# A causal mask made by matrix products: its two factors in float32r instead of bf16

**Profile.** One profiled execution on the slowest core, in us unless ns is written; L12 is line 12 of the kernel. 1 busy time (PEld: TensorE's weight loads), 2 busy tenths in 40 slices (PEclk: granted clock), 3 DMA queues, 4 the chain that ended last, 5 costly groups with the idle time before them and its releaser, 6 DMA issues.

```text
span 1992.4 us, 31450 instructions
## 1 busy us (share of the span) xinstructions
PE 1833.5 (92%) x11944; PEld 1043.4 (52%) x11960; DVE 1354.5 (68%) x1826; ACT 1096.6 (55%) x2066; POOL 301.3 (15%) x246
## 2 busy tenths in 40 slices
PE   6988999999999999996988999999999997999998
PEld 5773333333333333333654555555555545888886
DVE  6878888888888888834665677777777711333333
ACT  3321777777777777773331466666666643333332
POOL 4433000000000000001112253000000002334433
PEclk9995999999999999998997799999999967999999
DMA  6594344344334444002788774747364301112110
GB/s 235 201 286 78 46 60 62 50 60 61 49 49 59 60 60 62 18 10 68 262 257 243 113 111 67 93 76 97 55 92 58 57 7 46 43 49 77 42 43 22
DMA packets 176570, 173.43 MB, mean 87 GB/s; under 512 B 80076, under 2 KB 132828, under 8 KB 174396
## 3 DMA queue, kind: packets, MB, share of 16 engines
q1 hardware_dynamic: 172860, 164.09, 42.1%
q0 software_dynamic: 1648, 5.13, 1.0%
q10 hardware_dynamic: 1936, 2.50, 0.4%
HBM read 98.85 MB, written 71.30 MB: 85 GB/s over the span
## 4 chain that ended last, share of the span: by engine, by line
PE 52%; issue 24%; DVE 7%; ACT 6%; DMA 4%; POOL 4%; SPq 1%; POOLq 0%; DVEq 0%; ACTq 0%
PE a_o_ps L905 13%; PE a_s L880 11%; ACT a_p L749 6%; PE g_up_ps L1735 5%; PE a_ring L856 5%; PE g_down_ps L1774 5%; PE g_gate_ps L1735 4%; PE r_pair_ps L534 4%; DVE rmax L779 3%; PE f_row_ps L1346 2%; PE r_v_ps L521 1%; DMA g_whole<-in_w_gate 1%; DMA k_scr<-f_parts 1%; PE g_t_ps L1744 1%; PE f_unit_ps L1372 1%
## 5 line engine op out<-in xcount | busy, mean ns | idle before, releaser
L779 DVE TENSOR_REDUCE rmax<-a_ring 128x1 f32<-128x1024 f32 (+6 forms) x864 | 957.3, 1142 | 207.7 <-PE a_ring L827 127.9
L749 ACT ACTIVATE a_p<-a_s 128x512 f32<-128x512 f32 (+1 forms) x1632 | 847.8, 593 | 384.7 <-PE a_s L880 350.7
L905 PE MATMUL a_o_ps<-a_p,v 128*32 128x512 f32 (+3 forms) x3584 | 440.2, 571 | 0.8 <-ACT a_p L749 0.7
L856 PE MATMUL a_ring<-k,q 62*128 62x512 f32 (+3 forms) x896 | 353.4, 470 | 26.5 <-DVE rmax L779 24.6
L880 PE MATMUL a_s<-q,k 64*128 64x512 f32 (+3 forms) x1132 | 348.4, 400 | 17.0 <-ACT a_p L749 8.2
L856 PE MATMUL a_ring<-a_k,a_q 62*128 62x512 f32 (+3 forms) x896 | 328.5, 437 | 19.6 <-DVE rmax L779 17.6
L880 PE MATMUL a_s<-a_q,a_k 64*128 64x512 f32 (+3 forms) x1044 | 315.9, 396 | 17.1 <-ACT a_p L749 11.3
L880 PEld LDWEIGHTS a_s<-q,k 64*128 64x128 f32 x1132 | 177.4, 190 | 207.1 <-ACT a_p L749 178.9
L880 PEld LDWEIGHTS a_s<-a_q,a_k 64*128 64x128 f32 x1044 | 164.2, 192 | 180.2 <-ACT a_p L749 155.1
L856 PEld LDWEIGHTS a_ring<-k,q 62*128 62x128 f32 x896 | 157.9, 203 | 70.4 <-DVE rmax L779 55.1
L856 PEld LDWEIGHTS a_ring<-a_k,a_q 62*128 62x128 f32 x896 | 144.7, 184 | 44.6 <-DVE rmax L779 29.5
(11 more groups left out here) (177 smaller groups left out, 2308.8 us busy)
## 6 DMA issues: line engine op xcount, KB each, us to landing
v<-v_scr SPq DMA_DIRECT2D x64, 256.0 KB, 12.6
q<-q_scr SPq DMA_DIRECT2D x108, 128.0 KB, 7.2
k<-k_scr SPq DMA_DIRECT2D x54, 256.0 KB, 9.1
a_q<-q_scr SPq DMA_DIRECT2D x96, 128.0 KB, 7.3
a_k<-k_scr SPq DMA_DIRECT2D x48, 256.0 KB, 9.3
v_scr<-r_v SPq DMA_DIRECT2D x8, 1024.0 KB, 4.6
q_scr<-r_parts SPq DMA_DIRECT2D x16, 512.0 KB, 4.5
k_scr<-r_parts SPq DMA_DIRECT2D x16, 512.0 KB, 3.5
```

The lines of the kernel that those rows point to most:

```text
L749: nc.scalar.activation(probs[j % 2][:, h:h + heads, lo:hi], s_ps[n % SB][:, 0:heads * (hi - lo)].rearrange("p (n w) -> p n w", n=heads), A ...
L779: nc.vector.tensor_reduce(out, scores, AX.X, ALU.max).then_inc(ring_free, 1)
L856: last = nc.tensor.matmul(ps[:, bank, at:at + hi - lo], q[rows, qt // CT, h + i, qt % CT * P:(qt % CT + 1) * P], k[rows, h + i, lo:hi], st ...
L905: last = nc.tensor.matmul(o_ps[h * VW:(h + 1) * VW, lo:CH], va[g % VSETS][:, kt, h, :], probs[j % 2][:, h, lo:CH], start=kt == 0, stop=kt ...
```

**Starting point.**

- median of 3 runs: 1987.51 us (1981.42 to 1988.18)
- profiled execution, its own time: 1994.35 us
- its span in the trace: 1992.4 us
- PE busy: 1833.5 us, 92%
- PEld (weight loads) busy: 1043.4 us, 52%
- DVE / ACT / POOL busy: 68% / 55% / 15%
- share of the chain that ended last: PE 52%, issue 24%, DVE 7%, ACT 6%, DMA 4%
- causal attention, mask products: from 1074.2 to about 1645 us of the span

**Task.**

```python
q, k, v = (x @ Wq.T), (x @ Wk.T), (x @ Wv.T)      # 16 heads of 16 columns, S = 1024
scores = einsum('bhqd,bhkd->bhqk', q, k) / sqrt(16)
causal = tril(ones((S, S)))
scores = where(causal, scores, finfo.min)
probs  = softmax(scores)
out    = einsum('bhqk,bhkd->bqhd', probs, v) @ Wo.T
```

**Modification.** The identity, `pick`, the causal pattern and the two `masks` are declared float32r (four bytes) instead of bf16 (two). GpSimd writes them and the DMA copies them through a float32 view. The products, their order and their number stay.

```diff
-        p.pick = p.sb("pick", [P, 2, P], BF16)
-        p.masks = [p.sb(f"mask{n}", [P, 2, P], BF16) for n in range(2)]
+        p.pick = p.sb("pick", [P, 2, P], F32R)
+        p.masks = [p.sb(f"mask{n}", [P, 2, P], F32R) for n in range(2)]
...
-                p.ident_bf = p.sb("ident_bf", [P, P], BF16, early)
-                p.causal = p.sb("causal", [P, 2, P], BF16, early)
+                p.ident_r = p.sb("ident_r", [P, P], F32R, early)
+                p.causal = p.sb("causal", [P, 2, P], F32R, early)
...
-        nc.gpsimd.memset(p.ident_bf[:], 0.0).then_inc(p.constants_set, 1)
-        nc.gpsimd.memset(p.causal[:], 0.0).then_inc(p.constants_set, 1)
+        nc.gpsimd.memset(p.ident_r[:].bitcast(F32), 0.0).then_inc(p.constants_set, 1)
+        nc.gpsimd.memset(p.causal[:].bitcast(F32), 0.0).then_inc(p.constants_set, 1)
...
-                sp.dma_start(p.pick[to, half, :], p.ident_bf[of, :]).then_inc(p.masks_in, 16)
+                sp.dma_start(p.pick[to, half, :].bitcast(F32), p.ident_r[of, :].bitcast(F32)).then_inc(p.masks_in, 16)
                 for form in range(2):
-                    sp.dma_start(p.masks[form][to, half, :], p.causal[of, form, :]).then_inc(p.masks_in, 16)
+                    sp.dma_start(p.masks[form][to, half, :].bitcast(F32), p.causal[of, form, :].bitcast(F32)).then_inc(p.masks_in, 16)
```

More of the change, by code:

```diff
@@ L164, in _ @@
         nc.gpsimd.memset(p.ident[:], 0.0).then_inc(p.constants_set, 1)
-        nc.gpsimd.memset(p.ident_bf[:], 0.0).then_inc(p.constants_set, 1)
-        nc.gpsimd.memset(p.causal[:], 0.0).then_inc(p.constants_set, 1)
+        nc.gpsimd.memset(p.ident_r[:].bitcast(F32), 0.0).then_inc(p.constants_set, 1)
+        nc.gpsimd.memset(p.causal[:].bitcast(F32), 0.0).then_inc(p.constants_set, 1)
         nc.gpsimd.memset(p.ones[:], 1.0).then_inc(p.constants_set, 1)
         pool.wait_ge(p.constants_set, 6)
-        for m, made in ((p.ident, p.ident_made), (p.ident_bf, shaped)):
-            nc.gpsimd.affine_select(out=m[:], in_=m[:], compare_op=ALU.not_equal, fill=1.0, base=0,
+        for m, made in ((p.ident[:], p.ident_made), (p.ident_r[:].bitcast(F32), shaped)):
+            nc.gpsimd.affine_select(out=m, in_=m, compare_op=ALU.not_equal, fill=1.0, base=0,
                                     pattern=[[-1, P]], channel_multiplier=1).then_inc(made, 1)
         for form, step in ((0, -1), (1, 1)):
-            nc.gpsimd.affine_select(out=p.causal[:, form, :], in_=p.causal[:, form, :], compare_op=ALU.is_ge, fill=MASKED, base=0,
+            nc.gpsimd.affine_select(out=p.causal[:, form, :].bitcast(F32), in_=p.causal[:, form, :].bitcast(F32), compare_op=ALU.is_ge, fill=MASKED, base=0,
                                     pattern=[[step, P]], channel_multiplier=-step).then_inc(shaped, 1)
```

**Estimate beforehand.** TensorE was taken to bound the causal attention. 448 narrow pairs at 0.10 us more made 45 us, half counted as 22 us, with wide masks free and constants negligible, giving 2008 us, range 1975 to 2036 us.

**Effect.** The kernel now needs 1.1% more time.

The changed kernel took 2013.18 us, median of 4 runs (2001.10 to 2015.59), against 1984.47 us before. The recorded ratio is 1.0111, with a 95% interval of 1.0076 to 1.0146: about 22 us slower, and the change is clear of noise. The profiled execution took 2012.95 us, its span is 2011.1 us. From the first to the last mask product the trace has 1076.0 to 1665.4 us, 589.4 us, where it had 1074.2 to 1645.0 us, 570.8 us; so 18.6 of the 18.7 us by which the spans differ lie between the first and the last mask product. Both of these stretches have a mean granted clock of 0.93, so the clock explains next to none of it.

What follows compares the result with a forecast made beforehand.

Steps and rivals of the forecast that it cites:

- TensorE sets the pace in the causal attention: Causal attention, about 550 us: TensorE busy 93% at full clock, so time taken or given in its queue mostly shows.
- The wide masks, 512 and 256 columns for the exponentials: Mask products on the exponentials' tiles: should cost what they did, as float32r score products that wide keep a similar pace.
- A narrow pair: Ring masks of 128 and 64 columns: 0.10 us more for each of 448 pairs, 45 us if all exposed.
- the 0.20 us that was forecast: Time of a narrow float32r mask pair on the ring, bound by its loads, against 0.10 us in bf16.
- Half of 0.10 us: Overlap of the two streams on different array rows: half of the narrow pairs' 45 us counted, 22 us.
- the sum of 22 us: Whole forecast slowdown in the causal attention: half the narrow pairs' 45 us, with nothing for the wide masks.
- The larger constants: Early GpSimd writes and DMA copies of the float32r constants: well under a microsecond.
- The strongest way to the other side: 592 mask calls save 0.04 us each without changes of kind: 24 us back, near 1965 us; faster by over 0.5%: 0.22.

**Why the prediction held, and where its steps missed.**

The change makes the kernel about 22 us slower by the recorded ratio of 1.0111 (medians 2013.18 against 1984.47 us), because in float32r each of the 1184 mask products brings a load of the stationary operand that takes 0.19 to 0.20 us where the bf16 load took 0.10 us, and TensorE, which paces the causal attention, no longer hides it all. The products for the tiles of the exponentials and those for the ring, whose tiles VectorE takes its row maxima from, are two streams that take turns on TensorE's queue. Two float32r loads for the same stream start 0.11 us apart, two bf16 ones 0.01 us, and a wide pair of masks (512 and 256 columns) is late by that: its second product starts 0.34 us after the first and no longer 0.23 us. For the narrow masks a third mask product, by zeros, on each of 448 ring tiles shows it at the full clock: a tile of 256 columns takes 0.33 instead of 0.30 us with the third product in bf16, 0.46 instead of 0.35 us in float32r, and 0.45 us when that product has 8 columns instead of 64. With 64 more columns on the second mask product, and no load more, it stays at 0.34 us, and the kernel at the changed kernel's ratio (1.0115 against 1.0111). No run separates the load from a fixed cost that a float32r product might have beside it, as every product here has its own load.

The Trainium skill, TensorE: Matmul & The Clock Gate, section "Weight-path perf modes — Fast Weight Load (FWL) and DoubleRow", says that the fast weight load is on for 128 weights of a kind other than FP32 and is measured at about twice the speed. The trace agrees with the factor of two, if float32r is taken to count as FP32: 99 ns for `pick` in bf16, 198 ns in float32r, for the same 64 by 128.

- TensorE sets the pace in the causal attention, so its lost time shows: right. Of 18.7 us by which the profiled spans differ, 18.6 us lie between the first and the last mask product, and VectorE's busy share in equal stretches fell from 74 to 71% while it waited.
- The wide masks, 512 and 256 columns for the exponentials, should cost what they did: wrong. With these alone in float32r the kernel took 2003.46 us, 17 us more than before by its ratio of 1.0083 (13 us by the medians). Their second product starts 0.34 us after the first and no longer 0.23 us, and the first score product waits 0.12 us behind them instead of 0.03 us. The prediction compared lone score products of that width with the masks, and did not look at the starts around a wide mask product in the kernel before, which show 0.23 and 0.03 us. The load accounts for it here too: the delay is as long as the 0.11 us by which the second load follows the first, 0.01 us in bf16. A slower pace of two float32r products of 512 columns side by side is ruled out: with bf16 wide masks in the stream beside it the float32r pair still takes 0.34 us, and a bf16 pair beside a float32r one keeps its 0.22 us. Nor are the float32r columns slower: a score product of 512 columns whose load was done before it started is followed in 0.24 us.
- A narrow pair (128 and 64 columns, 448 pairs on the ring) should grow by 0.10 us, 45 us in all, of which half shows: the size was off. In the trace such a tile takes 0.35 us instead of 0.30 us, so 0.05 us and not 0.10 us, and with the ring's masks alone in float32r the kernel took 2001.98 us, 11 us more (1.0055), or 0.025 us a pair. The two products of a pair still follow in 0.06 to 0.07 us; only the product behind them comes later, so that the pair takes 0.14 us and not the 0.20 us that was forecast. That 0.20 us came from score products of 128 columns said to be 0.08 and 0.12 us apart; they are 0.11 us apart within their stream, and the 0.08 us came of ending the count at a product of the other stream. Half of 0.10 us was a guess for overlap; half of 0.05 us is what showed.
- So the sum of 22 us came out as measured by luck: one term was twice too large and another, taken as nothing, was at least as large as it. The intervals of the two runs overlap; with the time at half clock counted half, as an estimate, the narrow and few wide masks of the ring cost 7 us and the wide ones of the exponentials 12 us. The range and the side held; the split between the masks didn't.
- The larger constants should cost well under a microsecond: the traces can't tell. The masks begin at 1074.2 us before and 1076.0 us after, and in the other kernels anywhere from 1072.5 to 1078.5 us.
- The strongest way to the other side, that bf16 between float32r costs a change of kind and that one kind would win 24 us: it fell. A float32r score product started 0.03 us after a bf16 mask product and 0.12 us after a float32r one. Kernels that mix the kinds were 1.0055 and 1.0083, the one with a single kind 1.0111.
- The clock had no part in the change itself that the traces show: it is 1.00 in the compared stretches of both traces and 0.93 between the first and the last mask product in both. It has a large part in the runs with a third float32r product. These took 2099.74 us with 64 columns and 2102.55 us with 8, some 87 to 92 us over the changed kernel by the means, of which 11 and 7 us remain when the time at half clock counts half; the bf16 one, which cost 3 us by its ratio, comes to 5 us in that way. Their times alone are therefore no measure of the queue.

**What to carry to other kernels.**

The mask products here, each with a stationary operand of its own, are priced by their loads and not by their columns: a tile with a third product takes 0.45 us when that has 8 columns and 0.46 us when it has 64. In such a place bf16 is the cheap kind wherever it holds the values well enough, as it does 0, 1 and about -1e30 for a mask, and mixing it among float32r products cost nothing visible. Look at the starts around every width of such a product, wide ones too, before one of them is called free. PE busy stood at 92% of the span before and after while the loads' share rose from 52 to 55%; the Trainium skill, Perfetto Trace Analysis, section "Identifying the Most-Contended Engine", advises to judge TensorE by MFU (the share of its peak arithmetic) and by the share of weight loads, not by the busy share of matmuls. This case agrees as to the last two; MFU was not worked out.

**What the runs showed of the hardware that was not expected.**

- The clock fell with more float32r products, not with idleness. At full clock the changed kernel had PE busy 94% and PEld 63 to 64% of its stretches. With 448 more narrow float32r products PE was busy 96 to 97% and PEld 66 to 68%, and the granted clock was 0.81 to 0.88, in short spells at 1.2 GHz between spells at 2.4 GHz. With 448 more bf16 products it stayed at 1.00 in the same stretches, PE at 93 to 94% and PEld at 56%. What exactly it reacts to was not tried.
- The clock fell as far with 8 columns in the third product as with 64: the whole program had 0.915 and 0.921, against 0.955 in the kernel before.
- A bf16 product of 64 columns with its own load, put between two others of its stream, cost 0.006 us of the kernel's time, within the error.
- Behind a first product of 512 columns, which one might think long enough to cover any load, the next one of the same stream came 0.11 us later in float32r than in bf16 (0.34 against 0.23 us), whatever the kind of the products in the other stream.
- With the ring's masks alone in float32r the clock was 0.97 to 0.99 in stretches where the whole change had 1.00, and 0.91 from the first to the last mask product, against 0.93. So a few of the microseconds that this kernel lost are the clock's, and why is open.
